# A gate tile's turn moved by one in a mixer's projection, and its x and B blocks loaded in two parts

### What is the reference?

```python
proj = jnp.einsum('bld,pd->blp', hidden_states, in_proj_w)
gate = proj[..., :I]; hbc = proj[..., I:I + CONV_DIM]; dt = proj[..., -H:]
conv = conv_bias
for k in range(K):
    conv = conv + pad[:, k:k + L, :] * conv_weight[:, k]
xBC = jax.nn.silu(conv)                       # split into x, B, C
dA = jnp.exp(softplus(dt + dt_bias) * A); dtx = dt_p[..., None] * x
def step(state, inp):
    state = state * dA_t[..., None, None] + dtx_t[..., None] * B_t[:, :, None, :]
    y_t = jnp.einsum('bhpn,bhn->bhp', state, C_t)
y = y + x * D
yn = (yg * lax.rsqrt(var + EPS)) * norm_weight * jax.nn.silu(gate)
out = jnp.einsum('bli,di->bld', yn, out_proj_w)
...
x = x + _layernorm(mixer(_layernorm(x)))
x = x + _layernorm(ffn(_layernorm(x)))
```

### Which lines change?

The tile order swaps the fourth and fifth tiles, so that the gate tile is the fifth and the last x tile the fourth. In the third chunk's step (c = 2) DVE now writes the fourth tile's xc and the fifth tile's gate; in the second chunk's step (c = 1) it does the taps of the third and the fourth tile one after the other, and the output's sum behind them; ACT's order follows. The blocks in `land` are loaded in two parts for every chunk: x, after x was transposed for the chunk before, and B, after B was transposed for the chunk before; B is neither loaded nor transposed for the fourth chunk, whose state nothing uses.

```diff
--- before.py
+++ after.py
@@ -35,14 +35,14 @@
 
 
 
-TILES = [(True, 2), (True, 3), (True, 4), (False, 0), (True, 5), (True, 0), (True, 1), (False, 1), (False, 2), (False, 3)]
+TILES = [(True, 2), (True, 3), (True, 4), (True, 5), (False, 0), (True, 0), (True, 1), (False, 1), (False, 2), (False, 3)]
 BANKS = [0, 1, 2, 0, 1, 2, 0, 1, 2, 1]
 ACC_SLOTS = [k % 2 if conv else None for conv, k in TILES]
 ALL_CONV = 7
 
 
 SLOTS = [([0], [1]), ([2, 3], [4]), ([5], [6, 7]), ([8], [9])]
-BY_TOKEN = [0, 1, 2, 4, 5]
+BY_TOKEN = [0, 1, 2, 3, 5]
 NBT = len(BY_TOKEN)
 EARLY = CT
 SPLIT_AT = [1, 1, 2, 2, 3, 3, 5, 5, 6, 6]
@@ -313,6 +313,11 @@
         def tanh_of(n, u):
             return th[:] if tanh_in_sbuf(n, u) else bank[BANKS[n]][:]
 
+        def last_in_th(n, u):
+
+            return max(v * NTILE + m + 1 for v in (u, u - 1) for m in range(NTILE)
+                       if v >= 0 and v * NTILE + m < u * NTILE + n and tanh_in_sbuf(m, v))
+
         def wait_tile_read(eng, n, u):
 
             if TILES[n][0] and tanh_in_sbuf(n, u):
@@ -452,10 +457,13 @@
 
             def load_x_blocks(u, c, q, part):
 
-                ks = range(NBT) if c > 0 else range(EARLY) if part == 0 else range(EARLY, NBT)
+                ks = range(EARLY) if part == 0 else range(EARLY, NBT)
                 for k in ks:
                     sp.wait_ge(s_xs[k], (u + 1) * 16)
-                wait(sp, bt_done, q)
+                if part == 0:
+                    wait(sp, xt_done, q)
+                else:
+                    wait(sp, bt_done, u * (NC - 1) + c)
                 for j in range(4):
                     sp.dma_start(land[j * 32:(j + 1) * 32, ks[0]:ks[-1] + 1, :].rearrange("p k i -> p (k i)").rearrange(
                         "p (k i a) -> p k i a", i=4, a=32), xs_blocks[u, c, j, :, ks[0]:ks[-1] + 1]).then_inc(s_land[part], 16)
@@ -499,6 +507,7 @@
             load_ecum(0, 0, 1, 0)
             load_x_blocks(0, 0, 0, 1)
             load_x_blocks(0, 1, 1, 0)
+            load_x_blocks(0, 1, 1, 1)
 
             def body(g):
                 for b, c, u, q, more, gn, bn in steps(g):
@@ -511,6 +520,8 @@
                         load_cum(g, b, c + 2, u, q + 2)
                         load_ecum(g, b, c + 2, u)
                         load_x_blocks(u, c + 2, q + 2, 0)
+                        if c + 2 < NC - 1:
+                            load_x_blocks(u, c + 2, q + 2, 1)
                     elif more:
                         load_cum(gn, bn, c + 2 - NC, u + 1, q + 2)
                         if c == 2:
@@ -521,6 +532,7 @@
                             load_x_blocks(u + 1, 0, q + 1, 1)
                             load_ecum(gn, bn, c + 2 - NC, u + 1)
                             load_x_blocks(u + 1, 1, q + 2, 0)
+                            load_x_blocks(u + 1, 1, q + 2, 1)
                     st = b * NC + c
                     if not last_group(g):
                         for n in range(NTILE):
@@ -696,7 +708,7 @@
                         last.then_inc(yo_done, 1)
                     if c < NC - 1:
                         pe.wait_ge(xw_done, nd + 1)
-                        pe.wait_ge(bt_done, q + 1)
+                        pe.wait_ge(bt_done, nd + 1)
                         if not (in_last_unit(q) and c > 0):
                             wait(pe, oacc_done, q - 1)
                         nc.tensor.matmul(B_OP[:], btok[:], xw[:].rearrange("p h d -> p (h d)"),
@@ -861,7 +873,7 @@
                                          scale=par[:, u // NB, p0 + TAPS - 1:p0 + TAPS], bias=par[:, u // NB, p0 + TAPS:p0 + TAPS + 1]
                                          ).then_inc(tap0, 1)
                 else:
-                    wait(act, xc_done, u * NTILE + n)
+                    wait(act, xc_done, last_in_th(n, u))
                     nc.scalar.activation(th[:], bank[BANKS[n]][:], ACT.Tanh, scale=0.5).then_inc(th_done, 1)
 
             def second_pass(n, u):
@@ -947,15 +959,17 @@
 
             slot(range(ALL_CONV + 1, NTILE), 0, 0)
 
-            def splits(g, st):
+            def split_inputs(g, st):
 
                 if not last_group(g):
                     for n in range(NTILE):
                         if SPLIT_AT[n] == st:
                             split_w(g + 1, n)
-                    for k in range(CT):
-                        if WO_AT[k] == st:
-                            split_wo(g + 1, k)
+
+            def split_output(g, st, turn):
+
+                if not last_group(g):
+                    split_wo(g + 1, [k for k in range(CT) if WO_AT[k] == st][turn])
 
             def body(g):
                 for b, c, u, q, more, gn, bn in steps(g):
@@ -964,18 +978,26 @@
                     wait_y(act, u, q, c)
                     wait(act, ssq_done, q)
                     nc.scalar.activation(ysq[:], ybuf[:].rearrange("p k i -> p (k i)"), ACT.Square).then_inc(sq_done, 1)
+                    st = b * NC + c
                     slot(SLOTS[c][0][:1] if more else [], bn, u + 1)
                     if c == 1:
-                        splits(g, b * NC + c)
+                        split_inputs(g, st)
+                        split_output(g, st, 0)
+                        if more:
+                            first_pass(3, bn, u + 1)
+                        split_output(g, st, 1)
                     if last_group(g):
                         for t in tiles_in_part(3, [b * NC + c - 1]):
                             copy_x2(t)
                     act.wait_ge(z_done, q + 1)
                     wait(act, op_done, q)
                     nc.scalar.activation(z_hi[:], zbuf[:], ACT.Copy).then_inc(z_hi_done, 1)
-                    slot(SLOTS[c][0][1:] if more else [], bn, u + 1)
+                    if c == 1 and more:
+                        second_pass(2, u + 1)
+                    elif more:
+                        slot(SLOTS[c][0][1:], bn, u + 1)
                     if c != 1:
-                        splits(g, b * NC + c)
+                        split_inputs(g, st)
                     slot(SLOTS[c][1] if more else [], bn, u + 1)
                     if not more and c == 2:
                         copy_levels(0)
@@ -1397,7 +1419,8 @@
             last.then_inc(pre_dve, 1)
             dve.wait_ge(pre_act, 7)
             nc.vector.tensor_scalar(ecum_h, ecum_h, 0.5, None, ALU.mult).then_inc(pre_dve, 1)
-            slot_ahead([3, 4])
+            slot_ahead([3])
+            slot_ahead([4])
             dve.wait_ge(pre_dve, 14)
             slot_ahead(range(5, ALL_CONV + 1))
 
@@ -1430,7 +1453,7 @@
                                         ).then_inc(xdt_done, 1)
             def state_operand(b, c, u, q):
 
-                dve.wait_ge(s_land[1], (u + 1) * 64)
+                dve.wait_ge(s_land[1], (u * (NC - 1) + c + 1) * 64)
                 wait(dve, dh_done, u * (NC - 1) + c)
                 nc.vector.transpose(btok[:], land[:, CT, :]).then_inc(bt_done, 1)
 
@@ -1482,10 +1505,21 @@
                         operands(*nxt, q + 1)
                     if nxt and c < NC - 1:
                         matrix(*nxt, q + 1)
-                        state_operand(*nxt, q + 1)
+                        if c < NC - 2:
+                            state_operand(*nxt, q + 1)
                     if first:
                         dve.wait_ge(s_scr, 32)
-                    slot(SLOTS[c][0] if more else [], bn, u + 1)
+                    if more and c == 1:
+                        second_use(1, bn, u + 1)
+                        first_use(2, bn, u + 1)
+                        first_use(3, bn, u + 1)
+                        second_use(2, bn, u + 1)
+                    elif more and c == 2:
+                        second_use(3, bn, u + 1)
+                        first_use(4, bn, u + 1)
+                        first_use(5, bn, u + 1)
+                    else:
+                        slot(SLOTS[c][0] if more else [], bn, u + 1)
                     if nxt and c == NC - 1:
                         matrix(*nxt, q + 1)
                         state_operand(*nxt, q + 1)
@@ -1496,7 +1530,9 @@
                     if not first:
                         gather_out(g if b or c else g - 1, (b * NC + c - 1) % NT, q - 1)
 
-                    if more:
+                    if more and c == 1:
+                        mean_square(q)
+                    elif more:
                         slot(SLOTS[c][1], bn, u + 1, lambda: mean_square(q))
                     if last_group(g):
                         for t in tiles_in_part(1, [b * NC + c - 1]):
```

### What did one profiled run look like?

The page is one execution under the profiler, slowest core; times in us unless marked ns, Lnnn a source line. Parts: engine busy times, 40 slices in busy tenths (PEclk is TensorE's granted clock), DMA queues, the critical chain, the costliest instruction groups (busy, mean ns, idle before and its releaser), DMA issues.

```text
span 1052.1 us, 17473 instructions
## 1 busy us (share of the span) xinstructions
PE 995.1 (95%) x5256; PEld 800.9 (76%) x5256; DVE 891.9 (85%) x1392; ACT 675.3 (64%) x1269; POOL 725.6 (69%) x681
## 2 busy tenths in 40 slices
PE   5889999999999999999999999999999778999994
PEld 4667888888888887888878787888887556777883
DVE  6779888888888888888888889898888998888887
ACT  3756666676666676756675767667664536788653
POOL 5257675676667666767776677576763765899986
PEclk9999999999999999999999999999999988999998
DMA  6255746565656465646555575656454630212212
GB/s 230 94 125 158 184 122 157 136 166 126 153 146 151 123 149 155 156 128 166 150 151 123 160 162 136 139 148 177 124 120 116 142 101 20 81 60 81 65 56 81
DMA packets 298013, 137.33 MB, mean 131 GB/s; under 512 B 175936, under 2 KB 266176, under 8 KB 297920
## 3 DMA queue, kind: packets, MB, share of 16 engines
q1 hardware_dynamic: 297920, 136.21, 50.0%
HBM read 112.57 MB, written 23.59 MB: 129 GB/s over the span
## 4 chain that ended last, share of the span: by engine, by line
PE 68%; DVE 17%; issue 6%; POOL 4%; ACT 3%; DMA 1%; DVEq 0%; SPq 0%; ACTq 0%; POOLq 0%
PE pair L575 16%; PE pair L577 16%; PE pair L576 15%; PE pair L760 5%; PE pair L761 5%; PE pair L685 4%; DVE acc L1296 4%; PE pair L693 3%; POOL xin L1242 3%; PE pair L702 3%; DVE xc L1317 1%; DVE oacc L1417 1%; DVE pair L1466 1%; DVE hst L1478 1%; DVE ln_st L1263 1%
## 5 line engine op out<-in xcount | busy, mean ns | idle before, releaser
L575 PE MATMUL pair<-xT_hi,w_hi 128*128 128x512 f32 x640 | 255.9, 400 | 3.6 <-DVE xc L1317 2.1
L577 PE MATMUL pair<-xT_hi,w_lo 128*128 128x512 f32 x640 | 250.4, 391 | 0.0
L576 PE MATMUL pair<-xT_lo,w_hi 128*128 128x512 f32 x640 | 250.2, 391 | 0.0
L1296 DVE SCALAR_TENSOR_TENSOR acc<-pair,par,acc 128x511 f32<-128x511 f32 (+2 forms) x288 | 214.2, 744 | 16.9 <-ACT acc L860 10.0
L1160 POOL TENSOR_TENSOR zbuf<-ybuf,gate 128x512 f32<-128x512 f32 x64 | 83.1, 1298 | 122.2 <-DVE ybuf L1469 117.9
L894 ACT ACTIVATE cumb<-cumb,tab 128x128 f32<-128x128 f32 x512 | 156.0, 391 | 2.9 <-DMA cumb<-cum_dram 2.9
L575 PEld LDWEIGHTS pair<-xT_hi,w_hi 128*128 128x128 f32 x640 | 120.7, 189 | 28.1 <-issue 5.2
L577 PEld LDWEIGHTS pair<-xT_hi,w_lo 128*128 128x128 f32 x640 | 120.6, 188 | 25.8
L576 PEld LDWEIGHTS pair<-xT_lo,w_hi 128*128 128x128 f32 x640 | 120.9, 189 | 23.4
L575 PE MATMUL pair<-wo_hi,z_hi 128*128 128x512 f32 x256 | 103.5, 404 | 7.0 <-DVE hst L1478 5.7
L1174 POOL TENSOR_TENSOR z_lo<-zbuf,z_hi 128x512 fp32r<-128x512 f32 x64 | 83.2, 1300 | 35.6 <-ACT z_hi L975 35.6
(11 more groups left out here) (156 smaller groups left out, 2216.7 us busy)
## 6 DMA issues: line engine op xcount, KB each, us to landing
cumb<-cum_dram SPq DMA_DIRECT2D x64, 512.0 KB, 6.4
xs_dram<-xc SPq DMA_DIRECT2D x80, 256.0 KB, 3.6
w_raw<-in_win SPq DMA_DIRECT2D x72, 256.0 KB, 3.3
land<-xs_dram SPq DMA_DIRECT2D x192, 80.0 KB, 2.5
ecum<-ecum_dram SPq DMA_DIRECT2D x96, 128.0 KB, 3.5
wo_raw<-in_wo SPq DMA_DIRECT2D x30, 256.0 KB, 4.3
f_q<-in_gu_q SPq DMA_DIRECT2D x14, 512.0 KB, 3.5
land<-xs_dram SPq DMA_DIRECT2D x64, 64.0 KB, 2.3
```

The costliest lines, as they stand in the source:

```text
L575: nc.tensor.matmul(o, l_hi, r_hi, start=first, stop=False)
L576: nc.tensor.matmul(o, l_hi, r_lo, start=False, stop=False)
L577: return nc.tensor.matmul(o, l_lo, r_hi, start=False, stop=final)
L1296: last = nc.vector.scalar_tensor_tensor(out=acc[:, k % 2, d:L], in0=bank[BANKS[n]][:, 0:L - d], scalar=par[:, u // NB, p0 + TAPS - 1 - d:p ...
```

### What were the times without the change?

| | before |
|---|---|
| time, median of 3 runs | 1054.13 us (1052.58 to 1055.01) |
| profiled execution: time, span | 1053.9 us, 1052.1 us |
| PE busy | 995.1 us (95%) |
| DVE busy | 891.9 us (85%) |
| POOL busy | 725.6 us (69%) |
| ACT busy | 675.3 us (64%) |
| from 98 to 850 us: PE busy, mean granted clock | 739.08 of 752.00 us, 1.00 |
| from 40 to 98 us: PE busy | 50.67 of 58.00 us |

### Did it help?

New time over old: 0.9875, so faster.

The changed kernel takes 1040.43 us (median of 4 runs, 1039.81 to 1041.33) against 1053.52 us before in the same comparison: 13.1 us less, a ratio of 0.9875 with a 95% interval of 0.9864 to 0.9887. The span of the profiled execution is 1038.6 us against 1052.1.

What follows compares the result with a forecast made beforehand. TensorE was taken to set the pace, busy for 95% of the span. Gains of 5.7 (hst waits) + 1 (start) + 0.5 (interrupted stream) were summed as 7 us, or 1047 us; 1047.5 was taken, range 1044.5 to 1052.

Steps and rivals of the forecast that it cites:

- the 5.7 us of idle: TensorE's output product waiting for hst, the new state from VectorE: 5.7 us in 15 waits, all expected to go.
- what the interrupted stream loses besides it: TensorE's products after a wait: removing the waits should give up to another 1 us, counted as 0.5.
- The forecast's own pair of figures: TensorE's chain: the first product after a wait took 0.47 us, against 0.24 between the next ones.
- hst 2 us earlier: VectorE, second chunk's step: taps ahead of the output's sum and gate into the third step bring hst about 2 us earlier.
- The start: Second chunk's blocks, waiting for x's transposition alone, come about 2 us forward; TensorE's idle there is smaller, so 1 us counted.
- the further transfers would cost nothing: DMA queue: the additional DMA issues cost nothing while the queue is ahead.
- The way to a slower kernel: Seventh tile's projection waits 0.8 us for xc in 15 units if hst comes no earlier: 12 us, 1059 us; slower 0.07.

### Why was the prediction wrong?

The direction was right and the size half of it: 1047.5 us (1044.5 to 1052) was forecast, a gain of about 7 us, and 13.1 us came (1040.43 against 1053.52).

**The main cause of the gain is the wait of TensorE's output product for hst, the new state from VectorE, in the third chunk's step, and it cost more than its idle time shows.** That step shrank from 14.77 to 14.22 us in 13 units (7.2 us), from 15.80 to 14.22 in unit 15 (the last that projects for a next one), and by about 1.0 us for this reason in the first unit: about 9.8 of the 13.1 us.

**The step that failed: the size of that term.** The forecast took the 5.7 us of idle that the waits list for hst, and for what the interrupted stream loses besides it added up to 1 us, counted as 0.5: 6.2 us. It measured 9.8. The 15 waits are drawn as 5.7 us; each cost about 0.28 us more than is drawn, 4.1 us in all. The forecast's own pair of figures, 0.47 us for the first product after a wait and 0.24 between the next ones, would have given 15 times 0.23, or 3.5 us, but it was not multiplied out. The trace before shows where the time goes (its row at 398.96, with 0.27 us of idle, lies between these):

```profile
398.07 0.39 PE L576 MATMUL pair<-xT_lo,w_hi 128*128 128x512 f32 x1
398.30 0.39 PE L577 MATMUL pair<-xT_hi,w_lo 128*128 128x512 f32 x1
...
399.27 0.40 PE L576 MATMUL pair<-wo_lo,z_hi 128*128 128x512 f32 x1
```

Products in a stream start 0.23 us apart but each is drawn 0.39 us long. From the start at 398.30 to that at 398.96 are 0.66 us, 0.43 more than 0.23; the drawn idle of 0.27 leaves out the 0.16 by which a drawn product reaches past its successor's start. The next start is 0.31 us on, 0.08 more. The step as a whole lost 0.55 us, twice the 0.27 drawn. The page "TensorE: Matmul & The Clock Gate" of the Trainium skill, in its part on the NX overlap, has the drain of one matmul overlap the fill of the next; the trace draws such an overlap, 0.39 us long and 0.23 apart. That the loss goes beyond the drawn idle is plainest in the kernel with only the tanh's wait loosened: its list of waits holds just 1.6 us for hst in 2 waits, none in a steady unit, yet its steady third steps still take 14.35 us, 0.13 over the 14.22 of the changed kernel.

**The mechanism behind it was named only in part.** The forecast had hst 2 us earlier by moving three taps ahead of the output's sum and the gate out of that stretch. hst did come 1.8 us earlier against TensorE's stream: it was 0.3 us late before, and has 1.5 us of room after. But the forecast did not single out a wait that the diff also loosens: the 0.73 us that VectorE waited for the gate's tanh came from a wait of ScalarE on the tile before. On the kernel before, with nothing else changed, that one line gives 1045.89 us against 1053.51, 7.6 us, and with the loads 9.7; the new order adds the last 3.4. The order alone cannot be set against this: with the old wait, ScalarE and VectorE would wait for each other in the new order, so the loosened wait is also what lets the gate move.

**The start was undersized.** 1 us was forecast besides the wait for hst, about 2.7 came: 0.80 and 1.26 us in the first unit's first two steps and 0.6 in the third. The forecast held TensorE's own idle there to be small. The trace before draws it as 2.07 us in three waits (0.72, 0.89 and 0.46), and the steps lost 0.6 us more than is drawn. With the loads alone changed, all three waits are gone, the three steps are 0.83, 1.26 and 0.62 us shorter, and the kernel takes 1051.08 us against 1053.51; its steady steps did not move. That the further transfers would cost nothing shows in these steady steps too: 14.74 to 14.78 us, as before.

**The end was left out.** In unit 15's fourth chunk and the next unit's first, steps went from 11.73 and 9.49 to 10.71 and 9.21 us, 1.3 us. There the chain that ends last runs mostly over VectorE, and the loosened wait of the eighth tile's tanh lets its gate follow at once. With that one wait put back into the changed kernel, these steps take 11.18 and 9.70 us; its time of 1041.48 us is by itself not clear of noise against 1040.43.

**The way to a slower kernel was named, but it opens by another cause.** The forecast feared for the seventh tile's projection, which after the swap needs the fourth tile's xc, if hst came no earlier. In the changed kernel xc ends 0.8 us before it is needed. With the taps put behind the output's sum in VectorE's order, and all else of the change kept, this wait appears, 0.34 us drawn and 0.6 us per third step, and the kernel takes 1051.4 us: nearly all the gain is gone, though hst is no longer late in the steady units. The forecast had counted the taps' place for hst; with the rest of the change it is what keeps that bank in time. Without it the fourth tile's tanh on ScalarE waits 4.07 us for the taps and holds up the next chunk's decays behind it.

The sum by stretches: 9.8 (hst) + 2.7 (the rest of the start) + 1.3 (the end) less 0.5 before the first chunk's product = 13.3 us, against the forecast's 5.7 + 0.5 + 1. The 0.5 us may be scatter between executions. The first unit's third step gained 1.63 us; of these 0.6 are the loads' (0.62 with the loads alone changed, 0.57 lost when they alone are put back into the changed kernel) and the other 1.0 is put to hst.

### What carries over to other kernels?

Price a recurring wait by the distance between starts of the same instruction in a step that has it and in one that has not, never by the drawn idle time of a pipelined engine: 0.27 us drawn was 0.55 us lost, and 0.13 us was lost with nothing drawn. Then multiply by how often it recurs. Before an operation is moved away from a late chain, look at what each engine in that chain waits for: one wait on a tile that shared no buffer was worth 7.6 us when loosened alone, and the new order then added 3.4. When a tile changes its place, its PSUM bank's next user and whatever stands behind it in the other engines' fixed orders must be timed as well, and checked for engines that would wait for each other.

### What did the runs show that was not expected?

A product that follows a wait is slow twice: drawn 0.47 us against 0.39, and its follower starts 0.30 to 0.31 us after it instead of 0.23, even where the drawn idle before it is zero. The first large product behind a chunk's small ones looks alike (0.48 and 0.32 us at 395.69 of the kernel before), with no idle shown. And with three taps put behind the output's sum and the mean square, the whole kernel took about 11 us more. Against TensorE's stream those taps ended 2.9 us later (3.4 us before the output product, where the changed kernel has 6.2), since VectorE waits 1.09 and 0.27 us in the work now ahead of them, and behind them stood 3.5 us of ScalarE's work that another chunk needed.
